# One matmul per head pair in the attention's value product of a vision-transformer block

### What does this kernel compute?

```python
h = _L0_tok_ref(x, L0_tok_W, L0_tok_b)                # 16x16 patches -> 256 features
h = concatenate([broadcast(cls_tok), h], axis=1)      # 37 tokens per image
h = h + attention(_layernorm(h))                      # 16 heads of 16, binarized weights:
#   q, k, v = x @ (mean|W| * sign(W)).T + b
#   att = softmax(q k^T / 4);  y = att v;  out = y @ (mean|Wp| * sign(Wp)).T + bp
h = h + ffn(_layernorm(h))                            # shared expert + 4 of 16 routed experts
```

### What does the change do?

The matmul of `attend` takes the transposed probabilities of both heads of a pair (74 columns) and the values of both heads (32 and a column of ones, for each of two images). There are 4 matmuls per step where there were 8. Half of the result (even queries on odd values and the reverse) is not wanted. It is carried through the division and the transposes back, which now have 74 rows, and dropped at the last eviction: ScalarE takes the odd head's rows with a scale that is zero on the even head's features (`odd_heads`), and VectorE adds the even head's (`heads_joined`). The masked scale `alpha_head` is made on GpSimd. The orders on ScalarE and VectorE change.

```diff
-    VC = DH + 1
+    VP = 2 * DH
+    VC = VP + 1
+    HP = HEADS // 2
...
-        vx = sb("vx", [TT, TILES, HEADS, 2, VC])
+        vx = sb("vx", [TT, TILES, HP, 2, VC])
...
             pool.wait_ge(wp_abs_done, 1)
             pool.tensor_tensor(wp_abs_sum[:], wp_abs[:, 0], wp_abs[:, 1], ALU.add).then_inc(wp_abs_sum_done, 1)
 
+
+            pool.wait_ge(alpha_v_done, DT)
+            pool.tensor_tensor(alpha_head[:], alpha_v[:, :, None].to_broadcast([128, DT, 2]),
+                               parity[:, None].to_broadcast([128, DT, 2]), ALU.mult).then_inc(alpha_head_done, 1)
 
             def mean_steps(ins, steps):
...
             magnitude_mean(0)
             exponentials(1)
             turned(0)
-            for q in range(1, QN):
-                if q + 1 < QN:
-                    exponentials(q + 1)
-                turned(q)
-                if q == 2:
-                    magnitude_mean(1)
-
-
-            def output(n):
-                act.wait_ge(alpha_v_done, 1)
-                act.wait_ge(yT_ps, n + 1)
-                act.activation(yT[:, 0, n * TT:(n + 1) * TT], ps[:, YT_PS[n], 0:TT], ACT.Identity,
-                               scale=alpha_v[:, 0:1], bias=vec[:, BV, 0:1]).then_inc(yT0_done, 1)
+            exponentials(2)
+            turned(1)
+            magnitude_mean(1)
+            exponentials(3)
+            turned(2)
+            turned(3)
+
+
+            def odd_heads(q):
+                mt, _ = divmod(q, TILES)
+                act.wait_ge(alpha_head_done, 1)
+                act.wait_ge(yT_ps, q + 1)
+                act.activation(y_odd[:, q], ps[:, YT_PS[q], 0:2 * TT].rearrange("p (i a t) -> p i a t", i=2, a=2)[:, :, 1],
+                               ACT.Identity, scale=alpha_head[:, mt, 1:2], bias=vec[:, BV, mt:mt + 1]).then_inc(y_odd_done, 1)
...
             centered_projection(0)
-            output(0)
+            odd_heads(0)
             centered_projection(1)
-            output(1)
+            for q in range(1, QN):
+                odd_heads(q)
...
+            def heads_joined(q):
+                mt, n = divmod(q, TILES)
+                dve.wait_ge(y_odd_done, q + 1)
+                dve.scalar_tensor_tensor(out=yT[:, mt, n * TT:(n + 1) * TT].rearrange("p (i t) -> p i t", t=T),
+                                         in0=ps[:, YT_PS[q], 0:2 * TT].rearrange("p (i a t) -> p i a t", i=2, a=2)[:, :, 0],
+                                         scalar=alpha_head[:, mt, 0:1], in1=y_odd[:, q], op0=ALU.mult,
+                                         op1=ALU.add).then_inc((yT0_done, yT1_done)[mt], 1)
 
             projection(0)
             sums(0)
             projection(1)
             normalised(0)
-            for q in range(1, QN):
-                sums(q)
-                normalised(q)
-            dve.wait_ge(alpha_v_done, DT)
-            for n in range(TILES):
-                dve.wait_ge(yT_ps, TILES + n + 1)
-                dve.tensor_scalar(yT[:, 1, n * TT:(n + 1) * TT], ps[:, YT_PS[TILES + n], 0:TT], alpha_v[:, 1:2],
-                                  vec[:, BV, 1:2], ALU.mult, ALU.add).then_inc(yT1_done, 1)
+            sums(1)
+            normalised(1)
+            heads_joined(0)
+            sums(2)
+            normalised(2)
+            heads_joined(1)
+            sums(3)
+            normalised(3)
+            heads_joined(2)
+            heads_joined(3)
...
-                for hd in range(2 * PAIRS):
-                    r, a = divmod(hd, 2)
-                    mm = pe.matmul(ps[0:T, Y_PS[q], hd * 2 * VC:(hd + 1) * 2 * VC], probsT[:, q, r, a * T:(a + 1) * T],
-                                   vx[:, n, mt * 2 * PAIRS + hd].rearrange("p i v -> p (i v)"), start=True, stop=True)
+                for r in range(PAIRS):
+                    mm = pe.matmul(ps[0:TT, Y_PS[q], r * 2 * VC:(r + 1) * 2 * VC], probsT[:, q, r],
+                                   vx[:, n, mt * PAIRS + r].rearrange("p i v -> p (i v)"), start=True, stop=True)
...
-                    mm = pe.transpose(ps[:, YT_PS[q], i * T:(i + 1) * T], y[:, n, i, mt * 128:(mt + 1) * 128],
-                                      ident[0:T, 0:T])
+                    mm = pe.transpose(ps[:, YT_PS[q], i * TT:(i + 1) * TT], y[:, n, i, mt * 128:(mt + 1) * 128],
+                                      ident[0:TT, 0:TT])
```

More of the change, by code:

```diff
@@ L105, in vit_block @@
         alpha_v = sb("alpha_v", [128, DT])
+        alpha_head = sb("alpha_head", [128, DT, 2])
         wv_copy = sb("wv_copy", [128, DT, D])
@@ L135, in vit_block @@
         probsT = sb("probsT", [TT, QN, PAIRS, TT])
-        ysum_r = sb("ysum_r", [T, QN, 2 * PAIRS, 2])
-        y = sb("y", [T, TILES, 2, D])
+        ysum_r = sb("ysum_r", [TT, QN, PAIRS, 2])
+        y = sb("y", [TT, TILES, 2, D])
+        y_odd = sb("y_odd", [128, QN, 2, T])
         yT = sb("yT", [128, DT, N])
@@ L203, in vit_block @@
         yT_ps, yT0_done, yT1_done = sems("yT_ps yT0_done yT1_done")
+        alpha_head_done, y_odd_done = sems("alpha_head_done y_odd_done")
         wp_abs_done, wp_abs_sum_done, alpha_p_ps = sems("wp_abs_done wp_abs_sum_done alpha_p_ps")
@@ L306, in _ @@
             for i in range(2):
-                const(pool.tensor_copy(vx[:, :, :, i, DH].rearrange("p n h -> p (n h)"),
-                                       image_of[:, i:i + 1].to_broadcast([TT, TILES * HEADS])))
+                const(pool.tensor_copy(vx[:, :, :, i, VP].rearrange("p n h -> p (n h)"),
+                                       image_of[:, i:i + 1].to_broadcast([TT, TILES * HP])))
             const(pool.memset(masked[:, :, E:], -1.0))
@@ L436, in values @@
                 for i in range(2):
-                    ins = act.activation(vx[:, n, :, i, 0:DH], ps[0:TT, V_PS[n], 0:D].rearrange("p (h d) -> p h d", d=DH),
+                    ins = act.activation(vx[:, n, :, i, 0:VP], ps[0:TT, V_PS[n], 0:D].rearrange("p (h d) -> p h d", d=VP),
                                          ACT.Copy, scale=image_of[:, i:i + 1])
@@ L599, in _ @@
             dve.wait_ge(v_ps, 2)
-            dve.tensor_tensor(vx[:, 1, :, :, 0:DH],
-                              ps[0:TT, V_PS[1], 0:D].rearrange("p (h i d) -> p h i d", i=1, d=DH).to_broadcast([TT, HEADS, 2, DH]),
-                              image_of[:, None, :, None].to_broadcast([TT, HEADS, 2, DH]), ALU.mult).then_inc(vx_done[1], 1)
+            dve.tensor_tensor(vx[:, 1, :, :, 0:VP],
+                              ps[0:TT, V_PS[1], 0:D].rearrange("p (h i d) -> p h i d", i=1, d=VP).to_broadcast([TT, HP, 2, VP]),
+                              image_of[:, None, :, None].to_broadcast([TT, HP, 2, VP]), ALU.mult).then_inc(vx_done[1], 1)
             def projection(kt):
@@ L613, in sums @@
                 dve.wait_ge(y_ps, q + 1)
-                Y = ps[0:T, Y_PS[q], 0:2 * PAIRS * 2 * VC].rearrange("p (h i v) -> p h i v", i=2, v=VC)
-                dve.reciprocal(ysum_r[:, q], Y[:, :, :, DH]).then_inc(ysum_done, 1)
+                Y = ps[0:TT, Y_PS[q], 0:PAIRS * 2 * VC].rearrange("p (r i v) -> p r i v", i=2, v=VC)
+                dve.reciprocal(ysum_r[:, q], Y[:, :, :, VP]).then_inc(ysum_done, 1)
             def normalised(q):
@@ L619, in normalised @@
                 dve.wait_ge(ysum_done, q + 1)
-                Y = ps[0:T, Y_PS[q], 0:2 * PAIRS * 2 * VC].rearrange("p (h i v) -> p h i v", i=2, v=VC)
-                dve.tensor_tensor(y[:, n].rearrange("p i (m h d) -> p m h i d", m=DT, d=DH)[:, mt], Y[:, :, :, 0:DH],
-                                  ysum_r[:, q, :, :, None].to_broadcast([T, 2 * PAIRS, 2, DH]), ALU.mult).then_inc(y_done, 1)
+                Y = ps[0:TT, Y_PS[q], 0:PAIRS * 2 * VC].rearrange("p (r i v) -> p r i v", i=2, v=VC)
+                dve.tensor_tensor(y[:, n].rearrange("p i (m r v) -> p m r i v", m=DT, v=VP)[:, mt], Y[:, :, :, 0:VP],
+                                  ysum_r[:, q, :, :, None].to_broadcast([TT, PAIRS, 2, VP]), ALU.mult).then_inc(y_done, 1)
+            def heads_joined(q):
[5 more added lines that the diff above has]
+                                         op1=ALU.add).then_inc((yT0_done, yT1_done)[mt], 1)
             projection(0)
```

### What did one profiled run look like?

How to read it: one execution, slowest core, us unless ns; L and a number is a source line. 1 busy time by engine, 2 the same in 40 slices (tenths; PEclk the granted TensorE clock), 3 DMA queues, 4 the chain that set the end, 5 groups by cost and what they waited for, 6 DMA issues and landing times.

```text
span 58.3 us, 1090 instructions; the slowest of 8 cores (55.3 to 58.3 us)
## 1 busy us (share of the span) xinstructions
PE 50.1 (86%) x374; PEld 44.0 (75%) x374; DVE 30.7 (53%) x107; ACT 22.8 (39%) x57; POOL 24.1 (41%) x49
## 2 busy tenths in 40 slices
PE   4980089997898999999999959999999999999930
PEld 1320089996894978887999959999789898989910
DVE  1023005710899899867342397998778583250040
ACT  4424006704879969767031409835032500000000
POOL 2867500170069999898999920291000000000000
PEclk9999955557999999999558999999999999999999
DMA  0494897999999999999994100000000000000012
GB/s 0 142 198 88 237 223 132 175 345 397 399 359 281 326 295 315 312 298 343 318 346 163 53 0 0 0 11 0 0 0 0 0 0 11 0 0 0 0 37 67
DMA packets 3782, 8.56 MB, mean 147 GB/s; under 512 B 576, under 2 KB 1216, under 8 KB 3776
## 3 DMA queue, kind: packets, MB, share of 16 engines
q1 hardware_dynamic: 3744, 8.48, 47.6%
q0 software_dynamic: 32, 0.01, 1.0%
HBM read 8.33 MB, written 0.15 MB: 146 GB/s over the span
## 4 chain that ended last, share of the span: by engine, by line
PE 49%; DMA 18%; DVE 13%; ACT 4%; SPq 4%; issue 3%; POOL 3%; DVEq 0%; ACTq 0%
DMA wT<-in_attn_wT 18%; PE ps L965 15%; PE ps L912 7%; PE ps L850 5%; PE ps L884 4%; PE ps L822 4%; PE ps L955 2%; PE ps L789 2%; SPq L228 2%; PE ps L836 2%; DVE g L660 2%; SPq L224 2%; DVE xn L648 2%; POOL q_par L337 2%; PE ps L904 2%
## 5 line engine op out<-in xcount | busy, mean ns | idle before, releaser
L965 PE MATMUL ps<-g,down 128*128 128x148 f32 x80 | 11.2, 293 | 0.0
L965 PEld LDWEIGHTS ps<-g,down 128*128 128x128 f32 x80 | 10.3, 190 | 0.4
L912 PE MATMUL ps<-xn,up 128*128 128x148 f32 x64 | 8.9, 293 | 0.0
L912 PEld LDWEIGHTS ps<-xn,up 128*128 128x128 f32 x64 | 8.3, 190 | 0.1
L368 POOL TENSOR_SCALAR_AFFINE_SELECT pick<-pick 48x2048 bf16<-48x2048 bf16 x3 | 6.0, 1998 | 0.4 <-POOL pick L366 0.2
L783 PE MATMUL ps<-xT,tokw_c 128*128 128x144 f32 x24 | 5.9, 444 | 0.0
L783 PEld LDWEIGHTS ps<-xT,tokw_c 128*128 128x128 f32 x24 | 5.8, 334 | 0.0
L509 ACT ACTIVATE th<-ps 128x296 f32<-128x296 f32 x8 | 3.3, 417 | 6.0 <-DVE g L660 4.9
L522 DVE TENSOR_SCALAR_CACHE_REDUCE w_copy_even<-tokw 128x256 f32<-128x256 f32 x3 | 1.3, 420 | 7.7 <-DMA tokw<-in_tok_w 7.7
L666 DVE TENSOR_TENSOR g<-g,ps 128x296 f32<-128x296 f32 x8 | 3.4, 457 | 2.9 <-PE ps L955 2.9
L660 DVE SCALAR_TENSOR_TENSOR g<-th,ps 128x296 f32<-128x296 f32 x8 | 3.5, 455 | 1.1 <-ACT th L509 0.9
(11 more groups left out here) (137 smaller groups left out, 92.4 us busy)
## 6 DMA issues: line engine op xcount, KB each, us to landing
up<-in_up_w SPq DMA_DIRECT2D x5, 512.0 KB, 11.3
down<-in_down_w SPq DMA_DIRECT2D x5, 512.0 KB, 16.1
wT<-in_attn_wT SPq DMA_DIRECT2D x4, 256.0 KB, 9.9
tokw<-in_tok_w SPq DMA_DIRECT2D x3, 256.0 KB, 7.1
wn<-in_attn_w SPq DMA_DIRECT2D x3, 256.0 KB, 9.6
xT<-in_patches SPq DMA_DIRECT2D x3, 144.0 KB, 7.2
out_hT<-res SPq DMA_DIRECT2D x2, 74.0 KB, 1.7
vec<-in_vectors POOLq DMA_DIRECT2D x1, 6.0 KB, 6.1
```

The source lines that it names most:

```text
L912: mm = pe.matmul(ps[:, U_RING[j % 4], i * N:(i + 1) * N], up[:, PAIR * j + i, kt], tokens[:, kt], start=(kt == 0), stop=(kt == DT - 1))
L965: mm = pe.matmul(ps[:, ACC[dt], 0:N], down[:, PAIR * j + i, dt * 128:(dt + 1) * 128], g[:, j, i], start=(j == 0 and i == 0), stop=(j == NP ...
```

### What were the times without the change?

| | |
|---|---|
| time, median of 3 runs | 59.98 us (59.94 to 62.31) |
| profiled execution | 59.98 us, span of its slowest core (core 1) 58.3 us |
| TensorE busy | 50.1 us (86%) |
| VectorE, ScalarE, GpSimd busy | 30.7, 22.8, 24.1 us |
| spans of the 8 cores | 55.3 to 58.3 us |
| granted clock of core 1, 18.8 to 27.7 us | 0.99 |
| the same, 27.7 to 30.1 us | 0.50 |
| the same, 30.1 to 34.2 us | 0.89 |
| the same, 34.2 to 56.0 us | 1.00 |

### What was predicted before the run?

The prediction took GpSimd's wait for alpha_head, which delays TensorE's opening matmul, as the bound, covering VectorE's 0.9 us and with the merged heads' gain not seen: 59.98 + 1.75 = 61.7 us, range 60.7 to 62.7 us.

### Faster or slower?

Run time went up by 3.8%.

The changed kernel took 62.45 us in the median of 9 runs (61.87 to 64.91), against 60.45 us in the median of 10 runs of the kernel before (59.42 to 62.31) taken with it. Some executions of either kernel fall into a slower state of the chip, and over the runs outside it the ratio of the two is 1.0385, with a 95% interval of 1.030 to 1.047, which is 2.3 us of 59.98. The profiled execution took 62.9 us. Its slowest core is core 6, with a span of 61.2 us.

What follows compares the result with a forecast made beforehand.

Steps and rivals of the forecast that it cites:

- GpSimd's steps start near 24.2 us, and the opening matmul slips by 1.75 us: GpSimd's five mean steps wait behind alpha_head, end near 28.6 us; TensorE's opening matmul moves from 26.93 to about 28.7 us.
- The slip reaches the end, and so 61.7 us: Layer norm, routing and experts hang on this stage, so the whole slip reaches the end: 59.98 + 1.75 = 61.7 us.
- a longer half-speed stretch: TensorE's clock: more idle time could as well lengthen the stretch at granted clock 0.50; no size given.
- The fuller matmuls keep the clock up, 60.5 us: Strongest way to not slower: projection matmuls at granted clock 0.50 regain up to 1.2 us; no chance of its own given.
- both waits: GpSimd's mean steps behind alpha_head, 1.75 us, and VectorE's sums(2) behind heads_joined(0), 0.9 us alone.
- VectorE's new order costs 0.9 us alone, and is covered by the first wait: VectorE's sums(2) stands behind heads_joined(0), which needs turn_back(0), a centred projection and a 0.41 us ScalarE eviction; 0.9 us alone.
- the first wait: On GpSimd: alpha_head waits for the second magnitude mean ahead of the five mean steps, delaying the opening matmul 1.75 us.
- 0.15 us less per attention step on TensorE, not seen at the end: Merged heads halve a step's matmuls on TensorE: 0.15 us less per step, at most 0.6 us in all, hidden by new waits.

### Why the direction was right and the size fell short

**The main cause.** The change put alpha_head, the masked scale, on GpSimd ahead of the five steps of the mean, and alpha_head waits for the second of ScalarE's two means of the absolute weights. GpSimd stood idle for 2.6 us, and the matmul that opens the mean of the projection, with everything behind it in TensorE's order, came 1.5 us later. With alpha_head moved to VectorE, and nothing else, the changed kernel took 59.46 instead of 62.45 us. With that wait and ScalarE's new order put alone into the kernel before, it took 62.21 us against 60.42. The merged heads are not the cause: with the wait away they cost nothing that shows.

- **"GpSimd's steps start near 24.2 us, and the opening matmul slips by 1.75 us": right, a little too large.** Counted from the start of wp_abs_sum, GpSimd's operation just ahead, the steps started after 3.53 us (forecast 3.75) and the matmul after 8.01 instead of 6.48 us, a slip of 1.53. The Trainium skill says of the engines' queues, in "TensorE: Matmul & The Clock Gate", "Architectural detail: the array is 16× 32×32, not 1× 128×128", that "ACT/DVE are strict FIFO; GPSIMD is per-Q7 strict FIFO". The trace agrees: GpSimd's mean steps had all their inputs and still stood 2.62 us behind alpha_head's wait.

- **"The slip reaches the end, and so 61.7 us": this is the step that failed.** The forecast carried the slip through at an unchanged clock. It named a longer half-speed stretch as possible and put it at nothing in the sum. On seven of the eight cores of the changed kernel the granted clock was 0.50 (1.2 instead of 2.4 GHz) for about 6.8 us, from shortly before or within TensorE's idle time of 1.35 us in front of the opening matmul. In the kernel before it was so on three cores, and on the other five for about 3.4 us. From the opening matmul to xn, VectorE's product in the second layer norm, the slowest core needed 7.26 instead of 6.03 us, another 1.23 us. The sum by the profiled cores is 1.53 + 1.23 + 0.10 = 2.86 us. By the ratio of the runs, 1.0385, it was 2.3 us, where 1.75 had been forecast. The forecast range, 60.7 to 62.7 us, holds the measured median, but only at its edge: its middle was 0.75 us too low. Filling the idle time with matmuls of zeros removed every long stretch and gave 1.4 us back (61.05 us), though the opening matmul came no earlier. The Trainium skill states in "TensorE: Matmul & The Clock Gate", "Part 1: The HAM clock gate", that a monitor sets the clock by how busy TensorE has been of late. By that rule idle time costs twice, once as waiting and once as a slower clock behind it. The trace agrees on the length of the stretch, with 0.55 against 0.72 granted from the opening matmul to xn. Idle time does not explain that the clock falls at all: in the kernel before it fell at 27.6 us, and the profile shows TensorE busy for all of the 8.77 us before.

- **What the longer stretch costs depends on GpSimd once more.** Behind the steps of the mean GpSimd fills pick, a tile of constants, in three operations of 2.0 us, and the change delayed them by 2.84 us (from 7.12 to 9.96 us after the start of wp_abs_sum). xn ended 0.32 us behind one of them wherever it had started well inside it. In the changed kernel the seven cores with a long stretch all started xn within the third, between 14.8 and 15.3 us, and all ended it at 16.55 to 16.57. On the five cores of the kernel before with a short stretch it ended at 13.72 to 13.74, behind the same third operation. The difference is as large as GpSimd's own delay. The one core of the changed kernel with a short stretch ended xn behind the second operation, at 14.4. From wp_abs_sum to the last result it took 37.00 us, the other seven 38.55 to 38.59. So the long stretch cost 1.6 us there, and only 0.3 to 0.6 us in the kernel before (36.09 to 36.33 against 35.72 to 35.75). The split into 1.53 and 1.23 us says where the time lay on TensorE. How much of the second part is the clock's and how much is pick's was not separated by a run.

- **"The fuller matmuls keep the clock up, 60.5 us": it did not come.** The way back through the clock was real, but only with both waits moved out of the way. With alpha_head on VectorE and the joins last, seven of eight cores kept the full clock in this stage, and the kernel took 58.39 us.

- **"VectorE's new order costs 0.9 us alone, and is covered by the first wait": right in size and in being covered, in part by luck.** The joins are VectorE's half of the last eviction, and they now stand between its sums. With alpha_head on VectorE, moving the joins behind all sums brought 1.07 us (59.46 to 58.39). Only 0.4 us of it is an earlier projection. The rest came from cores that kept the full clock, and the one core that did not gained nothing (35.75 against 35.74 us from wp_abs_sum to the last result). With GpSimd's wait in place the order hardly shows: the kernel before with that wait and the old order of VectorE took 62.21 us, the changed kernel 62.45.

- **"0.15 us less per attention step on TensorE, not seen at the end": right.** The 16 matmul records of a step took 0.69 us in the chain before. The 8 records now take 22.04 - 21.52 = 0.52 us to the next weight load.

What stays open: the gain of the merged heads by themselves. The kernels without the wait also have ScalarE's new order, and the kernel before with that order alone was not run.

### What carries over to other kernels?

A small new operation is priced by the wait it carries and by what stands behind it in the order of its engine, not by its own length: alpha_head takes 0.2 us and cost 3.0. Before adding one, look in the timeline at what its inputs wait for, and put it on the engine, and at the place, where they are already done. When a change makes a hole in TensorE's work, price the granted clock behind the hole too, on every core, since here the stage behind the hole lost nearly as much as the hole itself. And follow the delayed engine further than the first operation that waits for it: GpSimd's later work moved as well, and VectorE met it.

### What did the runs show of the hardware?

**The half-speed stretch differs between cores that run the same program, and its length went with where it began.** In one execution of the changed kernel core 2 had a short stretch and core 6 a long one. Windows of 22 to 37 us, core 2 and then core 6 (the granted clock is the third number from the end):

```profile
22.00:37.00 15.00, 12.84 (x100) 12.08 (x98) 8.00 (x30) 6.82 (x17) 11.71 (x10) 0.89 0.55 188
...
22.00:37.00 15.00, 12.24 (x91) 11.37 (x89) 6.97 (x23) 5.63 (x18) 12.10 (x10) 0.77 0.55 182
```

Core 2 took 37.00 us from wp_abs_sum to the last result and core 6 took 38.59, for the same gap in TensorE's work (1.36 and 1.35 us). On core 2 the gap ended at 26.14 us and the clock fell behind it. On core 6 the gap ended at 27.34 us and the clock fell inside it. The windows on both sides of the fall, core 2 and then core 6:

```profile
22.00:26.22 4.22, 2.06 (x27) 1.74 (x24) 2.37 (x9) 2.35 (x7) 3.85 (x6) 1.00 0.97 331
26.25:29.60 3.35, 3.35 (x14) 3.09 (x15) 0.69 (x3) 0.57 (x2) 3.20 (x2) 0.50 1.02 340
...
22.00:27.00 5.00, 3.18 (x43) 2.79 (x40) 3.69 (x16) 3.56 (x11) 4.01 (x6) 1.00 1.02 331
27.01:33.80 6.79, 6.46 (x26) 6.21 (x27) 1.23 (x4) 1.11 (x4) 6.29 (x5) 0.50 0.45 159
```

It was the same on all 16 cores of the two kernels with the gap, the changed one and the kernel before with GpSimd's wait: on the 14 with a long stretch the clock fell before the opening matmul started, on the two with a short one 0.1 us after. So the longer stretch came where the clock had fallen before the gap was over, and filling the gap removed the long stretches. But the clock falls without such a gap, too. In the kernel before it fell on every core, with a long stretch on three, though TensorE worked through this stage. Core 1 up to the fall:

```profile
18.80:27.57 8.77, 8.77 (x112) 7.56 (x112) 7.45 (x23) 7.10 (x20) 8.18 (x11) 1.00 0.99 314
```

**VectorE's product of two SBUF tensors waited for GpSimd.** The same xn, 128x296, took 0.47 us in one kernel and 1.59 us in another, and in both GpSimd was working on pick, three operations of 2.0 us each. In the kernel with the filled gap the first of them starts at 29.86 us, so the second ends near 34.0, and xn ends at 32.73 + 1.59 = 34.32 us. On the changed kernel's core 6 they start at 29.29, the second ends near 33.4 and the third near 35.6, and xn ends at 34.60 + 1.29 = 35.89. It is so in every trace: over the 8 cores of all six kernels xn started inside a pick operation 43 times, and 40 times it ended 0.32 us behind that operation's end. The other three started in its last 0.1 us and took 0.47 us. Where pick was over, 5 times, xn took 0.47 us. So xn's length depends on where it meets pick, between 0.47 and 2.15 us, the longest on core 1 of the kernel with alpha_head on VectorE. The Trainium skill describes this in "SBUF — State Buffer", "SBUF: two separate sides": a VectorE operation with two SBUF inputs and a GpSimd operation that reads SBUF take a shared pair of ports by an exclusive lock, for the whole instruction. The trace agrees: pick reads and writes SBUF, xn has two SBUF inputs, and it took 0.47 us free of pick and 1.59 us against it. That pick is the partner was read from these ends, and no run took it away.
